# Cross-attention on 32-row head slots, without restacking transfers, with normalisation on GpSimd

### Which function is being tuned?

```python
# x, ctx: (8, 256, 256) float32
xn = layernorm(x)                          # over the last axis
q, k, v = xn @ wq + bq, ctx @ wk + bk, ctx @ wv + bv
# 16 heads of 16 columns each
scores = einsum('bhqd,bhkd->bhqk', q, k) / sqrt(16)
out = einsum('bhqk,bhkd->bhqd', softmax(scores), v)
x = x + merge_heads(out)
x = x + block(layernorm(x))                # two layers: rotary window attention, gated feed-forward
```

### Which lines change?

The 16 heads are laid out four to a group, each in a slot of 32 rows: 16 rows for one part of the vector and 16 for another. The weights of keys and queries are laid out so (each head's 16 columns twice, one behind the other), so the projection itself yields the slots, in four groups of 256 columns per operand where there were two. The keys are kept as a high and a low fp32r part, each repeated in both halves of the slot; the queries have the high part in the first half of the slot and the low part in the second. A score product is then two fp32r matmuls of 32 rows, and the maximum is subtracted by a bf16 matmul of 32 rows. The maximum is spread over the slots by GpSimd before it is transposed. `restack` and the DRAM tensor behind it are gone. GpSimd subtracts the mean and multiplies by the inverse deviation for both layer norms, and adds the residual; VectorE did both. The order of the stages changes: scores and exponentials go four heads at a time, with four PSUM banks of their own, and three banks serve all else but the values. The biases of keys and queries come in with 16 small transfers.

```diff
-        sel[h, h] = sel[32 + h, h] = 1.0
...
+        slot = VW * (h % 4)
+        sel[slot + h, h] = sel[slot + XD + h, h] = 1.0
+    low = (np.arange(P)[:, None] % VW >= XD).astype(np.float32)
+    return {"c_rot": rot, "c_mask": mask, "c_sel": sel, "c_low": low, "c_ident": np.eye(P, dtype=np.float32)}
...
+        other, ahead = (1, 0) if b == 0 else (0, 1)
+        return [("lead", b, 0, 0), ("kq", other, ahead, 0), ("exp", b, 0, 0), ("heads", b, 0, 0), ("max", other, ahead, 0),
+                ("kq", other, ahead, 1), ("ln", b, 1, 0), ("exp", b, 0, 1), ("heads", b, 0, 1), ("max", other, ahead, 1),
+                ("exp", b, 0, 2), ("heads", b, 0, 2), ("max", other, ahead, 2), ("norm", b, 1, 0),
+                ("exp", b, 0, 3), ("max", other, ahead, 3), ("v", other, ahead, 0), ("turn", b, 1, 0),
+                ("heads", b, 0, 3), ("mT", other, ahead, 0), ("out", b, 0, 0)]
...
-    ring, own = (0, 1, 2, 3, 4, 5), (6, 7)
+    BEFORE = [entry for entry in SCHEDULE if entry[2] == 1]
+    GROUPS = XH // 4
+    exp_ring, ring, own = (0, 1, 2, 3), (4, 5, 6), (7,)
...
-            def restack(m, b):
-                sp.wait_ge(*p3_ready.of(m, 2 * b + 2))
-                for c in range(2):
-                    sp.dma_start(dram["parts"][b, c].rearrange("s (k p) t -> p s k t", p=P),
-                                 parts[:, b, c]).then_inc(parts_out[b].sem, 16)
-                sp.wait_ge(*probs_used.of(m - 1, XH * (b + 1)))
-                sp.wait_ge(*parts_out[b].of(m, 2))
-                for c in range(2):
-                    for g, pair in enumerate(PART_PAIRS):
-                        sp.dma_start(stack[XD * g:XD * (g + 1), b, c],
-                                     dram["parts"][b, c, pair[c]].rearrange("(h r) t -> r h t", r=XD)
-                                     ).then_inc(stacks_in[b].sem, 16)
             def body(n, last):
-                for b in range(2):
-                    if not last:
-                        load(n + 1, b)
                 for b in range(2):
                     sp.wait_ge(*x1_ready.before(n, T * (b + 1)))
                     sp.dma_start(xres[:, b], io["x"][n * 2 + b].rearrange("(t p) d -> p t d", p=P)).then_inc(xres_in[b].sem, 16)
+                    if not last:
+                        load(n + 1, b)
...
-                                for i, (a, z) in enumerate(((hi, whi), (hi, wlo), (lo, whi))):
+                                heads = slice(4 * (2 * g + half), 4 * (2 * g + half) + 4)
+                                for i, (at, z) in enumerate(((hi, 0), (hi, 1), (lo, 0))):
...
-                                        at, wt = a[:, b, s, d], z[:, w, d]
...
+                                        w = wslot[z][:, s, d, heads].rearrange("p h s r -> p (h s r)")
+                                        mm = pe.matmul(bank(c, b, g)[:, half * N:(half + 1) * N], w, at[:, b, s, d],
...
+                        pe.wait_ge(*klo_ready.of(m, GROUPS * b + g + 1))
+                        pe.wait_ge(*qs_ready.of(m, GROUPS * b + g + 1))
+                        for pair in ((0, 1), (2, 3)):
                             for t in range(T):
-                                mm = pe.matmul(bank(("s", b, h))[:, t * N:(t + 1) * N], stack[:, b, 1, h, t * P:(t + 1) * P],
-                                               stack[:, b, 0, h, :], start=True, stop=True)
-                            mm.then_inc(fills(("s", b, h)), 1)
+                                for i, ks in enumerate((khi, klo)):
+                                    for j in pair:
+                                        h, rows = 4 * g + j, slice(VW * j, VW * (j + 1))
+                                        if t == 0 and i == 0:
+                                            wait_emptied(pe, n, ("s", b, h), stages, last)
+                                        mm = pe.matmul(bank("s", b, h)[:, t * N:(t + 1) * N], qs[rows, b, g, t * P:(t + 1) * P],
+                                                       ks[rows, b, g, :], start=(i == 0), stop=(i == 1))
+                                        if t == T - 1 and i == 1:
+                                            mm.then_inc(fills("s", b, h), 1)
                     if stage == "mT":
-                        pe.wait_ge(*max_ready[b].of(m, XH))
+                        pe.wait_ge(*spread.of(m, b + 1))
...
+                    def scores(g):
+                        for k in range(T):
+                            for i in range(3):
+                                for j in range(4):
+                                    h, rows = 4 * g + j, slice(VW * j, VW * (j + 1))
+                                    if k == 0 and i == 0:
+                                        wait_emptied(pe, n, ("e", b, h), stages, last)
+                                    to = bank("e", b, h)[:, k * N:(k + 1) * N]
+                                    if i < 2:
+                                        mm = pe.matmul(to, (khi, klo)[i][rows, b, g, k * P:(k + 1) * P], qs[rows, b, g, :],
+                                                       start=(i == 0), stop=False, skip_group_check=True)
+                                    else:
+                                        mm = pe.matmul(to, sel[rows, h, :], mrow[rows, b, :], start=False, stop=True,
+                                                       skip_group_check=True)
+                                        if k == T - 1:
+                                            mm.then_inc(fills("e", b, h), 1)
+                    if stage == "lead":
+                        pe.wait_ge(*mrow_ready.of(n, b + 1))
+                        scores(0)
...
+                        if g + 1 < GROUPS:
+                            scores(g + 1)
...
+                for j in range(4):
+                    for s in range(2):
+                        act.dma_start(bias[VW * j + XD * s:VW * j + XD * (s + 1), c],
+                                      io[w].rearrange("(g j r) -> j r g", j=4, r=XD)[j],
+                                      allow_slow_non_contiguous=True).then_inc(biases_in, 16)
...
+            act.wait_ge(biases_in, 16 * 18)
...
+                    if stage == "kq":
+                        act.wait_ge(*full(m, "k", b, g))
+                        for half in range(2):
+                            c = 2 * g + half
+                            act.activation(khi[:, b, c], bank("k", b, g)[:, half * N:(half + 1) * N], ACT.Identity,
+                                           bias=bias[:, 0, c:c + 1]).then_inc(khi_ready.sem, 1)
+                        act.wait_ge(*full(m, "q", b, g))
+                        for half in range(2):
+                            c = 2 * g + half
+                            act.wait_ge(*(qs_ready.of(m, c + 1) if b == 1 else qs_ready.before(m, GROUPS + c + 1)))
+                            act.activation(qlow[:, c], bank("q", b, g)[:, half * N:(half + 1) * N], ACT.Identity,
+                                           scale=low[:, 0:1], bias=low_bias[:, c:c + 1]).then_inc(qlow_ready.sem, 1)
                     if stage == "mT":
-                        act.wait_ge(*full(m, ("mT", b)))
-                        act.activation(mrow[0:XH, b, :], bank(("mT", b))[0:XH, 0:N], ACT.Copy).then_inc(m1_ready[b].sem, 1)
...
+                        act.activation(mlow[:, :], bank("mT", b)[:, 0:N], ACT.Copy, scale=low[:, 0:1]).then_inc(mlow_ready.sem, 1)
+                    if stage == "exp":
+                        for j in range(4):
...
+                            act.activation(probs[:, i % X_SLOTS, :], bank("e", b, h)[:, :],
+                                           ACT.Exp, scale=XD ** -0.5).then_inc(probs_ready.sem, 1)
...
+            def normalise(m, b, s, src, dst, ready):
+                pool.tensor_tensor(dst[:, b], src[:, b], mv[:, b, s, :, 0].unsqueeze(2).to_broadcast([P, T, D]),
+                                   ALU.subtract).then_inc(centred[s].sem, 1)
+                pool.wait_ge(*centred[s].of(m, b + 1))
+                pool.wait_ge(*rstd_ready[s].of(m, b + 1))
+                pool.tensor_tensor(dst[:, b], dst[:, b], rstd[:, b, s].unsqueeze(2).to_broadcast([P, T, D]),
+                                   ALU.mult).then_inc(ready.sem, 1)
...
+                    if stage == "ln":
+                        root(m, b, 0)
+                        normalise(m, b, 0, xin, xn, xn_ready)
+                    if stage == "mT":
+                        pool.wait_ge(*max_ready[b].of(m, XH))
+                        pool.wait_ge(*(full(m, "mT", 0) if b == 1 else full(m - 1, "mT", 1)))
+                        pool.tensor_tensor(nm8[:, :, :, :], nm[:, b].unsqueeze(2).to_broadcast([P, T, 8, XH]),
+                                           zeros[:, :].unsqueeze(1).unsqueeze(1).to_broadcast([P, T, 8, XH]),
+                                           ALU.add).then_inc(spread.sem, 1)
+                    if stage == "out":
+                        for t in range(T):
+                            pool.wait_ge(*att_ready.of(n, T * b + t + 1))
```

(109 more changed lines are left out.)

242 lines of the change are left out of this document (88 added, 154 removed).

### What did one profiled run look like?

One profiled execution on the slowest core, in us unless ns is written; L12 is line 12 of the kernel. 1 busy time (PEld: TensorE's weight loads), 2 busy tenths in 40 slices (PEclk: granted clock), 3 DMA queues, 4 the chain that ended last, 5 costly groups with the idle time before them and its releaser, 6 DMA issues.

```text
span 1137.7 us, 20659 instructions
## 1 busy us (share of the span) xinstructions
PE 883.0 (78%) x6456; PEld 714.6 (63%) x6456; DVE 680.2 (60%) x1823; ACT 530.3 (47%) x1310; POOL 468.4 (41%) x617
## 2 busy tenths in 40 slices
PE   3468667476737898889789879867997897898888
PEld 3245455354525687679569657745785695687667
DVE  4337567275559547655854865396567549646654
ACT  2034334244444644564464365526545643744553
POOL 2001111011028446445644645554556347446534
PEclk9689889799868899789799888877997899899789
DMA  4979859989800110011001003300110010010011
GB/s 136 123 109 103 116 122 117 134 97 120 253 19 1 29 48 19 0 55 37 0 28 46 18 10 114 125 1 9 46 37 0 28 46 18 28 37 28 0 37 55
DMA packets 98792, 66.79 MB, mean 59 GB/s; under 512 B 13468, under 2 KB 97616, under 8 KB 98640
## 3 DMA queue, kind: packets, MB, share of 16 engines
q1 hardware_dynamic: 97264, 65.57, 30.1%
q10 hardware_dynamic: 1504, 0.92, 0.3%
HBM read 43.40 MB, written 18.87 MB: 55 GB/s over the span
## 4 chain that ended last, share of the span: by engine, by line
PE 22%; issue 19%; DVE 15%; POOL 12%; ACT 2%; SPq 1%; POOLq 0%; DMA 0%; DVEq 0%; ACTq 0%
PE l_ps L1109 9%; POOL l_probs L1289 8%; PE l_ps L1120 3%; DVE r_rot L1376 3%; PE l_ps L1011 3%; DVE l_ssq L1369 3%; PE l_ps L1093 2%; POOL l_rnorm L1277 2%; PE l_ps L1060 2%; DVE r_rot L1380 2%; DVE r_rot L1378 2%; PE l_ps L1046 1%; DVE l_h L1449 1%; PE l_ps L985 1%; DVE r_rot L1386 1%
## 5 line engine op out<-in xcount | busy, mean ns | idle before, releaser
L1289 POOL TENSOR_TENSOR l_probs<-l_probs,l_share 128x128 f32<-128x128 f32 (+1 forms) x256 | 121.7, 511 | 131.2 <-DVE l_share L1405 131.2
L1277 POOL TENSOR_TENSOR l_rnorm<-l_ssq,l_mhalf 128x8 f32<-128x8 f32 x64 | 129.2, 2020 | 57.7 <-DVE l_ssq L1384 54.6
L1186 ACT ACTIVATE l_probs<-l_probs,l_nm 128x128 f32<-128x128 f32 (+1 forms) x256 | 112.9, 443 | 59.1 <-DVE l_nm L1398 59.1
L1046 PE MATMUL l_ps<-r_ident,l_probs 128*128 128x128 f32 x384 | 89.1, 369 | 44.8 <-POOL l_probs L1289 44.1
L1398 DVE CUSTOM_DVE_ANT_0 l_probs<-l_ps,l_mask,l_rnorm 128x128 f32<-128x128 f32 (+1 forms) x256 | 90.3, 412 | 39.8 <-PE l_ps L1035 39.7
L1317 POOL TENSOR_TENSOR l_ulo<-l_uf,l_uhi 128x256 fp32r<-128x256 f32 x96 | 71.3, 760 | 95.4 <-ACT l_uhi L1238 95.2
L1046 PEld LDWEIGHTS l_ps<-r_ident,l_probs 128*128 128x128 f32 x384 | 55.9, 183 | 72.4 <-DVE l_nm L1398 40.9
L636 DVE TENSOR_REDUCE x_nm<-x_ps 128x2 f32<-128x512 f32 x128 | 78.3, 684 | 33.4 <-PE x_ps L410 33.2
L1466 DVE SCALAR_TENSOR_TENSOR l_uf<-l_ps,r_b,l_sq 128x256 f32<-128x256 f32 x96 | 46.0, 480 | 83.1 <-ACT l_sq L1232 83.1
L525 ACT ACTIVATE x_probs<-x_ps 128x512 f32<-128x512 f32 x128 | 69.6, 603 | 43.4 <-PE x_ps L427 43.4
L1232 ACT ACTIVATE l_sq<-l_ps,r_b 128x256 f32<-128x256 f32 x96 | 45.4, 473 | 86.8 <-PE l_ps L1109 80.1
(11 more groups left out here) (151 smaller groups left out, 2374.8 us busy)
## 6 DMA issues: line engine op xcount, KB each, us to landing
x_stack<-parts SPq DMA_DIRECT2D x128, 128.0 KB, 8.6
parts<-x_parts SPq DMA_DIRECT2D x16, 384.0 KB, 3.7
r_yn<-y SPq DMA_DIRECT2D x18, 256.0 KB, 2.8
l_x<-x SPq DMA_DIRECT2D x16, 256.0 KB, 2.9
y<-l_h SPq DMA_DIRECT2D x16, 256.0 KB, 2.1
out_dram<-l_x SPq DMA_DIRECT2D x16, 256.0 KB, 2.2
r_rot<-in_wqkv SPq DMA_DIRECT2D x4, 768.0 KB, 7.0
x_xin<-in_x SPq DMA_DIRECT2D x8, 256.0 KB, 9.4
```

The source lines that it names most:

```text
L1046: mm = pe.transpose(bank("pT", b, head)[:, dst * P:(dst + 1) * P], probs[:, head, src * P:(src + 1) * P], ident[:, :])
L1186: last = act.activation(probs[:, head, at], probs[:, head, at], ACT.Exp, scale=-1.0, bias=nm[:, b, head, t:t + 1], accum_out=total[:, b, h ...
L1277: pool.tensor_tensor(rnorm[:, b, t, c], ssq[:, b, t, c], mhalf[:, :], ALU.pow).then_inc(norm_ready.sem, 1)
L1289: last = pool.tensor_tensor(p, p, share[:, b, head, t:t + 1].to_broadcast([P, (t + 1) * P]), ALU.mult)
```

### How long did it take before?

| | |
|---|---|
| time, median of 3 runs (lowest to highest) | 1138.88 us (1134.16 to 1144.02) |
| profiled execution, its time and its span | 1139.74 us, 1137.7 us |
| TensorE busy, share of the span | 883.0 us, 78% |
| VectorE | 680.2 us, 60% |
| ScalarE | 530.3 us, 47% |
| GpSimd | 468.4 us, 41% |
| granted TensorE clock, mean | 0.876 |
| transfers issued by SyncE into `stack` | 128, 8.6 us from issue to landing (median) |
| first work of the next block on TensorE | at 325.07 us |

### What was predicted before the run?

No engine was taken as full in the cross-attention; TensorE also waits for operands and loads. 22 + 40 + 17 less 23, less 10, gives 46 us, taken as 50 (25 to 85): 1088 us, range 1055 to 1114.

### Faster or slower?

The kernel now needs 3.9% more time.

The changed kernel takes 1182.26 us (median of 4 runs, 1180.15 to 1189.0) against 1139.29 us before (4 runs, 1134.16 to 1144.02): ratio 1.0388, 95% interval 1.0327 to 1.045. It is slower, where the forecast was faster. The profiled execution has a span of 1180.2 us, against 1137.7 us.

The account below looks back on a forecast made before the run.

Parts of the forecast that it names:

- the 10 us charged for new waits between engines: Cross-attention: 10 us lost as the maximum's reductions share three banks and scores and exponentials alternate four heads at a time.
- its 30.9 us of waits: TensorE's waits for restacked operands; most of these and the context waits was to go, an estimated 40 us inside the pairs.
- the wait for the context: TensorE's 38.6 us for context loads queued behind the restacking; most was to go, within the estimated 40 us.
- the named way to a slower kernel: Score products: 32-row matmuls do not overlap, adding 8 us per batch on TensorE, about 1155 us; slower had chance 0.07.
- the first scores 20 to 25 us earlier: Front before the first scores: about 40 us in place of 63 without restacking, 20 to 25 us saved.
- 23 us were charged for the doubled projections: TensorE's key and query projections: 24 more matmuls per batch at about 0.118 us, 2.8 us per batch, 23 us in all.
- 17 us, at best, for the wait for the normalised x: TensorE's wait of 17.1 us for the normalised x: 17 us saved at best, by placing it later.
- 22 forecast: The front's saving as entered in the sum: 22 us, from an estimate of 20 to 25 us.
- 47 forecast: 40 and 17, less 10: TensorE's waits in cross-attention: 40 us saved inside the pairs, 17 us for normalised x, less 10 us of new waits.

### Why was the prediction wrong?

**The main cause.** The changed kernel took 1182.3 us against 1139.3 us because ScalarE's list of stages puts, twice in each batch, the splitting of the next batch's keys and queries ahead of exponentials whose banks TensorE needs next. With splitting and exponentials exchanged on ScalarE alone at these two places ("the exchange" below), and nothing else, the kernel took 1124.4 us, 57.9 us less, and was 1.3% faster than the kernel before (ratio 0.9875, interval 0.9819 to 0.993). TensorE's wait for exponentials in front of score matmuls went from 24.8 to 2.0 us.

**How waits of 25 us cost 58 us.** The 22.8 us that TensorE waited less are under half of it. Between first and last scores the exchange took TensorE's idle time from 59.1 to 31.4 us (27.7 us) and its busy time from 238.1 to 206.0 us (32.1 us) with the same instructions. The busy time holds two things. A group of matmuls whose banks come free one by one counts as busy throughout: four score matmuls took 1.94 us behind a wait and 0.39 us without. And a lower clock stretches all: the busy time of each 2 us stretch, times the share of full speed that its granted clock lacks, adds up to an estimated loss of 50 us in the changed kernel, 34 us with the exchange, and 15 us in the kernel before (waits within busy time are counted in, so the two parts overlap). The windows of the changed kernel around one of those waits, and of the kernel with the exchange at the same place; the columns are the stretch in us, its length, the busy time of TensorE's matmuls and weight loads, VectorE, ScalarE and GpSimd, the granted clock, the DMA share and GB/s:

```profile
224.00:228.00 4.00, 4.00 (x48) 3.70 (x49) 2.75 (x10) 0.40 (x2) 1.42 (x2) 1.00 0.04 16
228.00:232.00 4.00, 2.19 (x13) 1.53 (x12) 1.76 (x5) 3.40 (x8) 2.96 (x4) 1.00 0.14 49
232.00:236.00 4.00, 3.90 (x43) 2.21 (x44) 0.00 (x0) 0.19 (x1) 0.00 (x0) 0.57 0.81 252
```

```profile
190.00:194.00 4.00, 4.00 (x53) 3.71 (x48) 2.07 (x9) 3.00 (x7) 2.70 (x5) 1.00 0.19 66
194.00:198.00 4.00, 3.28 (x57) 2.18 (x50) 2.77 (x6) 2.85 (x6) 1.70 (x2) 1.00 0.19 67
198.00:202.00 4.00, 4.00 (x52) 3.60 (x55) 1.96 (x4) 1.86 (x4) 0.00 (x0) 1.00 0.93 280
```

In the changed kernel TensorE is busy 2.19 of 4 us over the wait and the clock then falls to 0.57, with the next stretch 3.90 us busy; with the exchange it stays at 1.00 through the same part of the schedule. The Trainium skill ("TensorE: Matmul & The Clock Gate", What's actually happening) has it that "the default state is throttled, and activity releases the throttle". These rows agree: the less busy stretch precedes the fall. But the trace of the kernel with a short maximum, shown further down, has the clock at 0.50 over 8 us with TensorE busy 7.62 us, and there the sentence does not say why; and the kernel with the exchange too has a stretch at 0.50 (179.8 to 185.8 us, TensorE busy 5.42 of 6 us). How the 57.9 us divide between wait and clock was not isolated by a run.

**Against the kernel before.** Between the first and last scores TensorE's idle time fell by 15.6 us only (74.7 to 59.1), since the waits for exponentials and for the maximum's reductions (53.0 us together) took most of what the restacking gave back, and its busy time grew by 63.4 us (174.7 to 238.1). By estimate, 20 us of this are the added projections (168 matmuls at 0.118 us) and 35 us the lower clock (50 less 15); the rest, with what the scores themselves saved, was not separated. The kernel before idled in long pieces, and the low level fell mostly on them, as in these rows of its trace, where TensorE does nothing:

```profile
211.00:213.00 2.00, 0.00 (x0) 0.00 (x0) 0.00 (x0) 0.00 (x0) 0.00 (x0) 0.50 1.28 112
213.00:215.00 2.00, 0.00 (x0) 0.00 (x0) 0.00 (x0) 0.00 (x0) 0.00 (x0) 0.50 1.27 108
```

In the changed kernel those two waits come 57 times, none longer than 1.7 us, and the low level falls on work.

**The step that failed.** The term that failed is the 10 us charged for new waits between engines. The prediction did name the point: scores and exponentials alternate four heads at a time over banks of their own, and the maximum shares three banks; the 10 us were for both. The charge stands beside busy times of whole engines, and no engine's list is walked through in order. The list itself stood in the diff: keys and queries of the next batch, then the exponentials, and ScalarE has work in both. ScalarE was busy 24.2 us of 66 in the kernel before and 106.2 of 297.2 us in the changed one, so it seemed to have room; but it was late and not full. The order of its list alone cost 57.9 us where 10 were charged for everything: mis-sized by 48 us at the least, and that turned the sign. The measured time is 94 us above the forecast; some 20 us more are the front, below, and what remains was not divided by a run. The other half of the charge, the maximum's banks, was real as a wait (28.2 us) and not the cause: with the reduction cut to a quarter the wait fell to 12.8 us and the kernel took 1198.2 us, slower still. The wait is as long with the exchange (28.7 us), and what it costs there was not run.

**What the prediction had right.** The restacking went entirely, with its 30.9 us of waits, and the wait for the context fell from 38.6 to 8.7 us. Matmuls on different row groups do overlap: 24 score matmuls of 32 rows took 1.07 us, 0.045 us each, where full matmuls took 0.11 us. The Trainium skill ("TensorEngine Tiling (Array Packing)", Key Properties) states that different tiles of the array can load weights and multiply in parallel, and this trace agrees. So the named way to a slower kernel, matmuls that do not overlap, is not the one that occurred.

**The front.** The prediction had the first scores 20 to 25 us earlier, and they came 2.1 us earlier (60.9 in place of 63.0 us). The bias loads of keys and queries became sixteen small transfers, which ScalarE issued ahead of its first computation, so that this began at 11.6 us, and the first projection started at 26.0 us in place of 14.3 us. With them on SyncE's queue and waited for later, in the kernel with the exchange, 12.5 us came back (1111.9 us) and the first scores started at 49.8 us. The prediction did not look at who issues them.

**The projections.** 23 us were charged for the doubled projections; cut to the old number (half of their products left out) in the kernel with the exchange they gave 15.4 us (1109.0 us). Cut in the changed kernel they gave 10.2 us, as the clock between the scores went from 0.81 to 0.72. The term was of the right size, somewhat too high.

**GpSimd.** The prediction saw room on GpSimd and set 17 us, at best, for the wait for the normalised x. With the norms and the addition put back on VectorE the kernel took 1190.8 us, 8.5 us more than with them on GpSimd, so this part of the change did not cost the time. The wait itself, 17.1 us in eight before, became one of 13.6 us in the front, and with the bias loads moved one of 3.0 us: once they are out of the way, most of the 17 us is gained.

**The sum after all.** With the exchange and the bias loads moved, a form of the change that keeps all of its work, the kernel took 1111.9 us against 1138.1 us before: 26 us faster, half of the 50 us forecast. Its rows show the terms: the first scores start 13.2 us earlier (22 forecast), TensorE's idle time between first and last scores falls by 42.7 us to 32.0 (47 forecast: 40 and 17, less 10), and its busy time there grows by 28.2 us to 202.9 (23 forecast). So with the order mended the terms come out near their sizes, but for the front.

### What carries over to other kernels?

When a change gives an engine new work in a list of stages that it runs in order, walk through the list of that engine at the place where another waits for it: here an engine busy 36% of the time (106.2 of 297.2 us) cost 57.9 us by the order of its stages. Put what frees a bank ahead of what prepares the next round. And read a saved wait together with the granted clock of the same stretch, since time taken off one row can come back in another.

### What did the runs show of the hardware that was not expected?

- The granted clock was lower with less work or a shorter wait. With the maximum's reduction cut, the clock between the scores was 0.69 (0.81 without the cut) and the kernel 16.0 us slower; with the projections cut it was 0.72. Over whole runs the means lie apart too, if narrowly: 0.829 to 0.841 and 0.839 to 0.851 in four runs each, against 0.852 to 0.869 of the changed kernel. In both, TensorE still waited for exponentials (24.8 us and 24.9 us, in 16 waits each). With those waits gone and the projections cut, the clock between the scores was 0.83. Why it fell was not isolated.
- TensorE can be busy most of the time at the lower level. The kernel with the short reduction, over twelve microseconds (stretch, length, busy time of TensorE's matmuls and weight loads, VectorE, ScalarE and GpSimd, then the granted clock, the DMA share and GB/s):

```profile
245.00:249.00 4.00, 3.62 (x27) 2.56 (x20) 0.99 (x4) 0.00 (x0) 0.00 (x0) 0.50 0.92 282
249.00:253.00 4.00, 4.00 (x21) 4.00 (x21) 0.87 (x2) 0.84 (x2) 0.00 (x0) 0.50 0.07 26
253.00:257.00 4.00, 2.09 (x11) 1.26 (x11) 1.86 (x8) 2.97 (x6) 0.20 (x1) 0.93 0.00 0
```

  The clock is 0.50 over eight microseconds with 7.62 us of work, first the last value products and 32-row matmuls of the maximum and then projections, and 0.93 in the stretch behind them. What holds it down was not isolated.
- The same code behind the cross-attention took 812.7 us in the profile of the kernel before and 806.0 us in that of the changed kernel, with a granted clock of 0.88 and 0.89.
